# Latent attention: units issued in twos on TensorE and VectorE

### Which function is being tuned?

```python
def _mla(h, Wq, Wdkv, Wuk, Wuv, Wo):
    B, S, D = h.shape                  # 4, 512, 256
    hd = D // HEADS                    # 16 heads of 16
    q = (h @ Wq).reshape(B, S, HEADS, hd)
    c = h @ Wdkv
    k = (c @ Wuk).reshape(B, S, HEADS, hd)
    v = (c @ Wuv).reshape(B, S, HEADS, hd)
    scores = jnp.einsum('bqhd,bkhd->bhqk', q, k) / jnp.sqrt(jnp.asarray(hd, h.dtype))
    causal = jnp.tril(jnp.ones((S, S), bool))
    scores = jnp.where(causal, scores, jnp.asarray(-1000000000.0, h.dtype))
    a = jax.nn.softmax(scores, axis=-1)
    out = jnp.einsum('bhqk,bkhd->bqhd', a, v).reshape(B, S, D)
    return out @ Wo
...
x = x + _mla(_rmsnorm(x, g1), Wq, Wdkv, Wuk, Wuv, Wo)
```

### What was edited?

TensorE issues two score units ahead of the loop, and then goes by twos: the values due for both, the fills of both, then the scores of the next two. VectorE does the same with evacuations and maxima; its `rows` of the next batch come before the evacuations, and the second maxima before the statistics of the later batches. ScalarE's order stays.

```diff
             scores(0)
-            for g in range(NU + TAIL):
-                if g + 1 < NU:
-                    scores(g + 1)
-                gg, j = divmod(g - 8, PU)
-                if 0 <= gg < B * LG and j < TB:
-                    values(gg, j)
-                for x in fills_at(g):
-                    fill(*x)
+            scores(1)
+            for u in range(0, NU + TAIL, 2):
+                for g in (u, u + 1):
+                    gg, j = divmod(g - 8, PU)
+                    if 0 <= gg < B * LG and j < TB:
+                        values(gg, j)
+                for g in (u, u + 1):
+                    for x in fills_at(g):
+                        fill(*x)
+                if u + 2 < NU:
+                    scores(u + 2)
+                    scores(u + 3)
...
             maxima(0)
+            maxima(1)
             rms(TB, NT)
-            for g in range(NU + TAIL):
-                b, w = divmod(g, UB)
-                if g + 1 < NU:
-                    maxima(g + 1)
-                for x in fills_at(g):
-                    evacuate(*x)
+            for u in range(0, NU + TAIL, 2):
+                b, w = divmod(u, UB)
                 if w == 0 and b + 1 < B:
                     rows(b + 1)
+                for g in (u, u + 1):
+                    for x in fills_at(g):
+                        evacuate(*x)
+                if u + 2 < NU:
+                    maxima(u + 2)
+                    maxima(u + 3)
```

### What did one profiled run look like?

One profiled execution on the slowest core, in us unless ns is written; L12 is line 12 of the kernel. 1 busy time (PEld: TensorE's weight loads), 2 busy tenths in 40 slices (PEclk: granted clock), 3 DMA queues, 4 the chain that ended last, 5 costly groups with the idle time before them and its releaser, 6 DMA issues. The chain is left out here.

```text
span 1845.3 us, 25067 instructions
## 1 busy us (share of the span) xinstructions
PE 1559.2 (84%) x8906; PEld 934.5 (51%) x8906; DVE 1119.5 (61%) x2032; ACT 820.1 (44%) x1415; POOL 262.8 (14%) x235
## 2 busy tenths in 40 slices
PE   3687874999999999999999998868999996249991
PEld 2445443554446454465445553355666765227670
DVE  4554465668775787757976578757767675301114
ACT  1454442454553445534454354414666663113332
POOL 3100000211121211212111121110000000332220
PEclk9998886999999999999999999977999998569995
DMA  4100002000100001000000000033000004322214
GB/s 117 46 1 1 1 1 60 1 13 13 29 13 6 13 13 35 12 7 7 13 13 13 7 12 7 18 113 65 1 1 2 1 1 143 128 79 64 63 59 147
DMA packets 63256, 61.77 MB, mean 33 GB/s; under 512 B 20544, under 2 KB 54336, under 8 KB 62880
## 3 DMA queue, kind: packets, MB, share of 16 engines
q1 hardware_dynamic: 59728, 50.83, 9.5%
q0 software_dynamic: 3408, 9.34, 1.4%
HBM read 41.21 MB, written 18.81 MB: 33 GB/s over the span
## 5 line engine op out<-in xcount | busy, mean ns | idle before, releaser
L1073 DVE TENSOR_SCALAR xa_ex<-xa_ex 128x1024 f32<-128x1024 f32 x256 | 183.2, 716 | 179.0 <-ACT xa_ex L960 177.6
L960 ACT ACTIVATE xa_ex<-xa_p_s 128x1024 f32<-128x1024 f32 x256 | 261.1, 1023 | 46.1 <-PE xa_p_s L818 45.9
L818 PE MATMUL xa_p_s<-xa_qT,xa_kT 64*128 64x512 f32 x1024 | 256.5, 618 | 10.2 <-ACT xa_kT L915 5.7
L829 PE MATMUL xa_p_o<-xa_ex,xa_kv 128*64 128x512 f32 x1024 | 250.6, 607 | 13.1 <-DVE xa_ex L1073 13.1
L1082 DVE TENSOR_TENSOR xa_acc<-xa_acc,xa_ex 128x1024 f32<-128x1024 f32 x192 | 256.2, 1334 | 6.6
L908 ACT ACTIVATE xa_kv<-xa_p_bg 128x512 f32<-128x512 f32 x128 | 77.1, 603 | 231.8 <-PE xa_p_bg L768 231.8
L757 POOL TENSOR_TENSOR xa_kv<-xa_t 128x256 f32<-128x256 f32 x64 | 67.3, 1052 | 725.3 <-DVE xa_t L989 725.3
L829 PEld LDWEIGHTS xa_p_o<-xa_ex,xa_kv 128*64 128x64 f32 x1024 | 61.4, 136 | 186.0 <-issue 149.0
L818 PEld LDWEIGHTS xa_p_s<-xa_qT,xa_kT 64*128 64x128 f32 x1024 | 87.3, 186 | 118.0 <-issue 61.1
L1467 ACT ACTIVATE la_prob<-la_p_s,la_nmx 128x512 f32<-128x512 f32 (+3 forms) x256 | 117.8, 534 | 29.8 <-DVE la_nmx L1559 29.8
L1559 DVE TENSOR_REDUCE la_nmx<-la_p_s 128x2 f32<-128x1024 f32 (+3 forms) x128 | 102.3, 820 | 33.7 <-PE la_p_s L1383 32.7
(11 more groups left out here) (293 smaller groups left out, 2596.0 us busy)
## 6 DMA issues: line engine op xcount, KB each, us to landing
xa_rcp<-xa_inverse_rows SPq DMA_DIRECT2D x62, 128.0 KB, 2.8
rows<-la_blank SPq DMA_DIRECT2D x39, 129.0 KB, 5.1
me_xt<-rows SPq DMA_DIRECT2D x39, 129.0 KB, 2.1
xw_cx<-in_ctx SPq DMA_DIRECT2D x4, 1024.0 KB, 5.6
me_w1s<-in_L_ffn_w SPq DMA_DIRECT2D x8, 512.0 KB, 10.2
me_w2s<-in_L_ffn_w SPq DMA_DIRECT2D x8, 512.0 KB, 9.7
me_w1s<-routed SPq DMA_DIRECT2D x8, 512.0 KB, 7.8
xw_cx<-in_L_xattn_Wkv SPq DMA_DIRECT2D x4, 512.0 KB, 5.3
```

Source lines behind the costliest of these rows:

```text
L818: last = nc.tensor.matmul(p_s[:, u % 2, j, :], kT[rows, p % 2, c * P:(c + 1) * P], qT[rows, p % 2, :], start=True, stop=True)
L829: last = nc.tensor.matmul(p_o[j * XD:(j + 1) * XD, :], kv[:, p % 2, c, P + j * XD:P + (j + 1) * XD], ex[:, u % 4, j, :], start=(c == 0), s ...
L960: nc.scalar.activation(ex[:, u % 4, :, :], p_s[:, u % 2, :, :], ACT.Exp, scale=XD ** -0.5).then_inc(m["exp_ready"], 1)
L1073: nc.vector.tensor_scalar(e, e, LO, HI, ALU.max, ALU.min).then_inc(m["clipped"], 1)
```

### How fast was the old version?

| what | us |
|---|---|
| the profiled execution's own time | 1847.04 |
| its span | 1845.3 |
| PE busy | 1559.2 (84%) |
| DVE busy | 1119.5 (61%) |
| ACT busy | 820.1 (44%) |
| span of the latent attention's units, by the trace | about 1245 to 1540 |
| PE, DVE, ACT busy in those 295 us | 283.0, 206.6, 177.3 |

### What was expected?

TensorE was taken as the bound, busy 283.0 of 295 us in the latent attention's units. Terms -11 + 8 - 7.5 + 3 = -7.5 us gave 1839.5 us, range 1827 to 1856 us 8 times in 10.

### Faster or slower?

The edit hardly moved the run time (+0.34%).

The change makes the kernel slower: 1854.55 us, median of 20 runs (1845.48 to 1860.24), against 1847.22 us for the kernel before beside them (20 runs, 1843.57 to 1851.41); the ratio is 1.0034, with a 95% interval of 1.0022 to 1.0045. The execution in the profile is one of the shorter ones, 1848.08 us.

What follows compares the result with a forecast made beforehand.

Steps and rivals of the forecast that it cites:

- the strongest way to the other side: Two fills in a row fill the PSUM banks during ScalarE's exponentials: 0.4 us in each of 48 pairs, 19 us; slower: 0.25.
- Fewer changes of kind: TensorE switches less between scores, values and fills: 0.34 us saved in 32 of 48 pairs, about 11 us.
- scores that need both exponentials of the pair before: TensorE waits half a us at scores in the pair opening each group, 16 times: 8 us more.
- the 7.5 us of such waits: Existing waits of the scores' weight loads for exponentials on TensorE; most were to be replaced, entered as -7.5 us.
- VectorE and ScalarE have room: In the latent attention's units TensorE is the bound, busy 283.0 of 295 us; the other two engines have slack.
- Rows ahead of the evacuations: VectorE's rows of the next batch, placed before its evacuations, may cost 1 us, three times: 3 us more.

### Why was the prediction wrong?

Forecast were 1839.5 us, faster than before; measured were 1854.55 us against 1847.22, a ratio of 1.0034. The time is the one that the prediction named for "the strongest way to the other side", about 1855 us, and inside its range of 1827 to 1856 us.

**The main cause.** A fill is a group of matmuls on TensorE, mostly the four transposes of a piece of probabilities, that fills one of three PSUM banks used in turn; the bank is free again when ScalarE or VectorE has evacuated it. In twos the fills of two units stand in a row, three to six of them. Before, scores or values stood between the fills of two units, and gave ScalarE and VectorE time to empty a bank. Now TensorE fills three banks in about 1.5 us and often stops at the fourth. The engines come late to the first: each does its work in order, and has just got the maxima or exponentials of two units. So the change costs 12.6 us inside fills and gives back 6.9 us, in the stretch from the first to the last "Y" fill (the fills that finish a batch; about 60 of the 96 units): there the time lost inside fills rises from 8.6 to 21.2 us, and over the whole stage of the latent attention, its start apart, the waits of TensorE at transposes rise from 2.0 us in 3 waits to 12.4 us in 27.

Two experiments bear this out. With two banks in place of three the order in twos lost 38.9 us in that stretch and the old order 17.9 us, of which the lower clock can account for 8.6 and 1.8 us. With only the values of two units together, and the fills one unit at a time as before, nothing was lost inside fills (7.9 us) and the kernel took 1840.21 us against 1845.98.

This is the opening of a group in the trace after, where no values are due and a batch's rows are scaled as well (start, duration, engine, line, names, shapes, count, idle before; L1563 is the maxima, L1471 the exponentials, L1364 the transposes, L1517 the scaling of rows, L1554 VectorE's evacuation):

```profile
1396.09 2.62 DVE L1563 TENSOR_REDUCE la_nmx<-la_p_s 128x2 f32<-128x1024 f32 x3 [0.43 <-PE la_p_s L1383]
...
1397.22 0.61 PE L1364 MATMUL la_p_f<-ident,la_prob 128*128 128x128 f32 x4
1397.35 1.27 ACT L1471 ACTIVATE la_prob<-la_p_s,la_nmx 128x512 f32<-128x512 f32 x2 [1.92 <-DVE la_nmx L1563]
...
1398.18 1.21 PE L1364 MATMUL la_p_f<-ident,la_prob 128*128 128x128 f32 x8 [0.35 <-ACT la_prob L1471]
...
1398.63 1.13 DVE L1517 TENSOR_SCALAR la_xn<-X,la_rstd 128x256 f32<-128x256 f32 x4
...
1399.68 1.28 DVE L1554 COPY la_pT<-la_p_f 128x512 f32<-128x512 f32 x2
...
1400.46 0.63 PE L1364 MATMUL la_p_f<-ident,la_oT 128*128 128x128 f32 x4 [1.07 <-DVE la_pT L1554]
```

Two waits of different kinds can be seen here. At 1398.18 a transpose waits 0.35 us for its own unit's exponentials, the two that begin at 1397.35: it starts 0.14 us after the first of them ends. At 1400.46 the fourth fill waits 1.07 us for a bank that was full before 1398: VectorE did two units' maxima until 1398.7 and the rows of the next batch until 1399.68 before it came to it. Of the 12.4 us, waits of the first kind are 1.9 us; banks that VectorE empties 7.0 us (2.5, and the nine waits of 4.5 us that the profile gives to "issue": each ends about 0.1 us after an evacuation by VectorE, so I count them there, from the times and not from a releaser); banks that ScalarE empties 3.5 us.

**Fewer changes of kind: right, and sized right.** The prediction took 0.17 us for each change of TensorE from one kind of work to another, and two changes less in each pair of units with values due: 0.34 us in 32 pairs, 11 us. The stretch holds 22 of these pairs, so 7.5 us; the trace has 6.9 us less there (4.2 at mask and fills, some of it waits of scores, and 2.7 at values), which makes 10 for 32. That the sum comes out so well is in part luck, since the price was taken from transposes followed by scores and used for all: between values of two units the saving is 0.13 us, and a mask followed by transposes, not values, saves 0.09. Values alone in twos keep most of it: 181.45 to 176.61 us in the stretch. The Trainium skill says in "TensorEngine Tiling (Array Packing)", section Key Properties, that changing the tiling mode drains TensorE. The trace agrees in kind: scores use 32 rows of the array and transposes 128, and eight transposes take 0.85 us before a fill and 1.02 us before scores.

**The step that failed: the sum put fills in a row at nothing and charged the scores instead.** The prediction charged 8 us for scores that need both exponentials of the pair before, and let it replace the 7.5 us of such waits that were there. Measured, that wait fell to 4.0 us. The likely reason, not tested by itself, is that TensorE is held in the fills ahead and comes to the scores later. For the fills in a row the sum had no term. The ring that holds them had been seen, but stood only in the sentence on the other side, as 0.4 us in each of 48 pairs. Its size was right: the 12.6 us fall on the transposes of about 30 pairs, 0.42 us a pair. Its reason was right only in part, as it named ScalarE's exponentials as what holds the ring. They hold some of it: with half of the exponentials left out, the order in twos still lost at least 3.5 of 5.6 us to the old one (184.42 against 179.84 us in the stretch, less the 1.1 us of one unit of scores that the stretch in twos has more), and every wait left at the fills, ten with 5.8 us, ended 0.10 us after an evacuation by VectorE. VectorE, with two units' maxima ahead of its evacuations and the split fills to finish after ScalarE, holds banks for longer in sum already in the change itself, 7.0 us of waits against 3.5.

Behind the missing term stands a reading of averages. The prediction took from the busy times (206.6 and 177.3 of 295 us) that VectorE and ScalarE have room. They are no busier after (201.4 and 172.1 us), and still come late to a bank, because of what stands ahead of it in their order at that moment.

**Rows ahead of the evacuations: the price was about right.** Three us were charged for three batches. In two of them the fourth fill of a row waits 1.07 us, as above, but in the same place of the old order TensorE waited 0.82 us for a bank of ScalarE; for the first of the three, at the start, TensorE waits 8.0 us for the rows against 6.2 before. That is some 2.3 us in all, though for the 8.0 us it is not shown that the new place of the rows is what costs it. The start as a whole is not the cause: with the first six units in the order of before, TensorE's wait there was 6.2 us again and the kernel took 1856.84 us.

**What stays open.** How the 12.6 us divide between TensorE's fills in a row and VectorE's new order was not measured: no run changed one of the two alone. A fourth bank could not be tried as the kernel stands: its tiles p_s (4), p_f (3) and p_o (1) are of one bank each, 512 float32 per partition. The Trainium skill's "PSUM — Partial Sum Buffer", section Specifications (TRN2), gives eight banks of 2 KiB, so these fill it.

### What carries over to other kernels?

Bring together on TensorE those pieces that end in no shared buffer, as the values here, and keep apart those that need a bank each from a short ring: other work between two fills is the time in which a bank is emptied. Before fills are put in a row, count banks against the longest row, and add for each the full way back to free: the work ahead of it in the emptying engine's own order, not the copy alone, and not the engine's busy share. A change that saves on one engine is to be read through the orders of all the others.

### What did the runs show of the hardware?

A wait inside a stream of transposes costs more than its idle time in the profile. In the trace after, the transpose that starts at 1394.27 has 0.45 us idle ahead of it, but from the start of the transpose before it (1393.55) to its own start pass 0.72 us, where 0.11 is the pace: 0.61 us lost. The idle time counts from the modelled end of the transpose before, 0.27 us after its start, and in an unbroken stream the next one starts well before that end.

From the end of an evacuation to the start of the transpose that waited for it pass about 0.05 us when ScalarE emptied the bank (1394.21 to 1394.27 in the trace after) and 0.10 us for VectorE (1400.36 to 1400.46).

A few us into the stage TensorE's granted clock falls to its lower level, 1.2 GHz in place of 2.4: matmuls run at half pace from 1248.4 us before, right after a wait of 1.4 us, and from 1242.6 us after, right after one of 0.9 us. The mean over 1245 to 1270 us is 0.56 before and 0.71 after. Over a whole execution the mean granted clock goes in part with the time: 0.930 to 0.932 in the five executions of the change under 1850 us, 0.924 to 0.930 in the other fifteen (1852.22 us and more). Where in the execution these differ is not shown, as one execution of each kernel was traced.
